# Four graph layers on one core: who fetches the rows of the two attentions over own logits

## The chip, the cores and the metric

One core of one Trainium2 chip runs the whole program in one launch. The metric is device time in microseconds (us) of one execution. The program has its own queue for each engine: TensorE (PE), VectorE (DVE), ScalarE (ACT), GpSimd (POOL) and SyncE (SP). DMAs here are issued from SyncE (plain ones) and from POOL (indirect ones, which gather rows by an index).

## The reference, cut to what matters

A graph has N = 5000 nodes with 128 features and E = 85,000 edges, sorted by the node that they end at (`dst`). Four layers follow each other, each behind a layer norm and a ReLU and with a residual addition: a mean over neighbours with a linear map, an edge network, two graph attentions of 16 heads whose logits are sums of a node's own logits, and one attention of two heads by dot products.

```python
def _gat_conv(x, src, dst, W, a_src, a_dst, bias):      # twice
    xh = (x @ W).reshape(N, HEADS, HEAD_DIM)
    al_s = jnp.einsum('nhc,hc->nh', xh, a_src)
    al_d = jnp.einsum('nhc,hc->nh', xh, a_dst)
    e = jax.nn.leaky_relu(al_s[src] + al_d[dst], NEG_SLOPE)
    m = jax.ops.segment_max(e, dst, num_segments=N)
    ex = jnp.exp(e - m[dst])
    denom = jax.ops.segment_sum(ex, dst, num_segments=N)
    msg = xh[src] * (ex / (denom[dst] + 1e-16))[:, :, None]
    return jax.ops.segment_sum(msg, dst, num_segments=N).reshape(N, HID) + bias
```

Each layer so needs, for every edge, one row of a table at the edge's source node.

## The kernel before, in words

**Tiles and steps.** The edges are cut into T = 665 tiles of 128 edges, one edge on each partition. The nodes are cut into 40 blocks of 128. A *step* is one tile against one block of destination nodes: where a block of nodes ends inside a tile, the tile has two steps. There are 665 + 39 = 704 steps, in 88 groups of G = 8, and 84 groups of tiles. The steps' work is done with matmuls against one-hot matrices (`Ob`, `Ot`) that the first pass builds and stores.

**Passes.** The program is a chain of passes, one block of code each: `sum_pass`, `mlp_pass`, then `softmax_pass` three times (lines 1995 to 1999): twice of kind "gat", with own logits (table rows of 128 + 16 columns), once of kind "dot" (rows of 256 columns). A pass loops over the 88 groups on every engine; `sweep` (line 53) writes the first and the last turns out and puts the rest into a hardware loop of RING = 4 groups. After its groups a pass makes the next table from the sums (a *phase*, such as `GatToGat`), and SyncE stores it; no pass fetches before its table is stored.

**Two ways to fetch.** In the sum, edge and gat passes POOL fetches *tiles* (`fetch_tiles`, line 1231): one indirect DMA of 128 rows for each of the 665 tiles, into a ring of tiles. SyncE then copies the row block of each *step* from the ring of tiles into the ring of steps (`copy_rows`, line 1263), eight DMAs a group, after a wait for the tile (`landed`) and for the free place in the ring of steps. When they have landed it marks the group (`copied`, line 1281), and POOL waits for that mark before it fetches into a place again:

```python
for j in range(a, z):
    eng.dma_start(to[:, p.k, j, :], of[:, bass.ds(at[j], 1), :]...)   # line 1278
eng.wait_ge(*ring_rows[p.k](p.i))
eng.sem_inc(copied.sem, 1)
```

In the "dot" pass POOL fetches the rows of each of the 704 *steps* straight into the ring of steps `GT` (`fetch_groups`, line 1216), four groups deep; a place is free when the values of four groups ago are written (`values`, line 1807).

**Order of the work in a gat pass.** On SyncE a turn is the eight copies of a group and then three loads of the next group (lines 1326, 1331 and 1837). On VectorE a turn for group p begins with line 1758, then line 1723, the first use of the rows of group p + 1 (it waits for `ring_rows`), goes on with the running maxima, the addition of the sums of group p - 2 (line 1820), the logits' bounds and ends with the values of group p (line 1807). ScalarE writes the row indices of the group four ahead into `srcI` (line 1291, after that place's fetch has landed), stages the destination logits (line 1595), takes the exponentials and notes the maxima. TensorE has a turn's matmuls (lines 1656 to 1701). In the last turns VectorE also begins the softmax denominators (`shares_early_1`, line 893, ahead of line 1723 of the last group).

**The index table.** `srcT` holds the row indices in the order of the tiles. For the "dot" pass SyncE loads the order of the steps over it at the end of the second gat pass (line 1852), and ScalarE's "dot" turns wait for it (`src_loaded`, line 1886). In the gat passes POOL's fetch of the fourth group also waits for `parted` (line 1246), as the splitting of the logits uses a part of the same buffer as the ring of tiles.

Of the kernel before, what the change touches and what calls it, by code (L numbers as in the profile page):

```python
# [52 lines left out]
def sweep(eng, n, turn, early=0, late=0, tail=0):  # L53

    head = -(-late // RING) if late else 1
    last = (n - max(early, tail)) // RING
    for p in range(-early, head * RING):
        turn(Place(p // RING, p % RING, p, n))
    with eng.Fori(head, last) as i:  # L59
        for k in range(RING):  # L60
            turn(Place(i, k, i * RING + k, n))
    for p in range(last * RING, n + late):
        turn(Place(p // RING, p % RING, p, n))


def program(nc, x, src, dst, w0, b0, w_edge, w_node, b_node, w1, as1, ad1, b1, w2, as2, ad2, b2,
# [31 lines left out]
    with ctx:  # L98
# [74 lines left out]
        def by_tiles(w):  # L173

            size = RING * G * w
            return (rows_of_edges[:, 0:size].rearrange("p (r g w) -> p r g w", r=RING, g=G),
                    rows_of_edges[:, size:2 * size].rearrange("p (n w) -> p n w", w=w))
# [4 lines left out]
        def heads(ap, h):  # L182
            return ap.rearrange("p g (h c) -> p g h c", h=h)
# [1044 lines left out]
                    ).then_inc(ring_tiles[p.k].sem, 16)  # L1228
            sweep(eng, n, turn)

        def fetch_tiles(eng, table, hold=None):


            tables_stored(eng)
            to = by_tiles(table.shape[1])[1]

            def has_landed(p, many=G):
                eng.wait_ge(*ring_tiles[p.k](p.i, many - 1))
                eng.sem_inc(landed.sem, 1)

            def turn(p):
                is_int = isinstance(p.g, int)
                if not (is_int and p.g < RING):
                    eng.wait_ge(*copied(loaded(eng, "over", tiles_over, p.g - RING, 1, NG - 1, for_waits=True)[0]))
                    apart(eng)
                if is_int and p.g == RING - 1 and hold is not None:
                    eng.wait_ge(*hold(0))
                eng.wait_ge(*index(p.g))
                apart(eng)
                many = T - p.g * G if is_int and p.g == NT - 1 else G  # L1250
                for j in range(many):
                    eng.indirect_dma_start(  # L1252
                        out=to[:, p.k * G + j, :], out_offset=None, in_=table,
                        in_offset=bass.IndirectOffsetOnAxis(ap=srcI[:, p.k, j:j + 1], axis=0),
                    ).then_inc(ring_tiles[p.k].sem, 16)
                    if j == G // 2 and not (is_int and p.g == 0):
                        has_landed(p.plus(-1))
                if many < G:
                    has_landed(p.plus(-1))
                    has_landed(p, many)  # L1260
            sweep(eng, NT, turn, tail=1)
# [21 lines left out]
        def has_tiles(p):  # L1283

            return not isinstance(p.g, int) or 0 <= p.g + RING < NT
# [195 lines left out]
        def mlp_pass(table, phase):  # L1481
            with nc.Block() as block:
# [4 lines left out]
                @block.sync  # L1487
                def _(eng):
                    def turn(p):
                        if p.has(0):  # L1490
                            copy_rows(eng, p, D, prodded)
                        if p.has(1):
                            load_hots(eng, p.plus(1), (onehot32,), (turned32,))
                    sweep(eng, NG, turn, early=1)
                    phase.sync(eng)

                @block.scalar
# [62 lines left out]
        def softmax_pass(kind, table, h, phase, to_x=None):  # L1560
# [1 line left out]
            HG, C = h * G, D // h  # L1562
            VW = D + h
            f0 = 0 if gat else D
            step_rows = by_tiles(VW)[0] if gat else GT
            flatT = psT[:, :, :].rearrange("p g e -> p (g e)").bitcast(F32)
            logT, segR = flatT[0:HG, 0:P], flatT[:, P:P + HG]
            maxima = psS[:, 0:G * (h + 1)].rearrange("p (g w) -> p g w", g=G)
# [11 lines left out]
            def by_head(ap):  # L1580
                return ap.rearrange("p (g h) -> p g h", g=G)
# [135 lines left out]
                   .then_inc(parted.sem, 1)  # L1717

            def dve_prod(eng, p):
                eng.wait_ge(*(ring_rows if gat else ring_tiles)[p.k](p.i))  # L1720
                eng.wait_ge(*toedge(p.g))
                if gat:
                    eng.tensor_tensor(by_head(lg2[:, 0:HG]), dst_logits, step_rows[:, p.k, :, D:D + h], ALU.add)\
                       .then_inc(prodded.sem, 1)
                else:
                    eng.tensor_tensor(prod[:, :, :], psD[:, :, :], GT[:, p.k, :, 0:D], ALU.mult).then_inc(prodded.sem, 1)  # L1726
# [76 lines left out]
            def dve_values(eng, p):  # L1803
                eng.wait_ge(*factor(p.g))
                eng.wait_ge(*sums(p.g - 2))
                v = V[:, p.q, :, 0:VW].rearrange("p g (h c) -> p g h c", h=h)
                eng.tensor_tensor(v[:, :, :, 0:C], heads(step_rows[:, p.k, :, f0:f0 + D], h), wide(factors, C), ALU.mult)\  # L1807
                   .then_inc(values.sem, 1)

            def dve_add(eng, p):  # L1810
# [11 lines left out]
            with nc.Block() as block:  # L1822
                @block.gpsimd
                def _(eng):
                    if gat:
                        fetch_tiles(eng, table, parted)
                    else:
                        fetch_groups(eng, NG, table, values)
                    phase.gpsimd(eng)

                @block.sync
                def _(eng):
                    def load(p):
                        load_hots(eng, p, (nmax, onehot32), (toedge if gat else turned32, maxedge))
                        eng.wait_ge(*segmax(p.g - RING))
                        apart(eng)
                        eng.dma_start(first[0:HG, p.k, :], first_drams[h][bass.ds(p.g * HG, HG), :])\
                           .then_inc(ring_first[p.k].sem, 16)

                    def turn(p):  # L1840
                        if p.has(0):
                            copy_rows(eng, p, VW, values)
                        if p.has(1):
                            load(p.plus(1))

                    if gat:
                        sweep(eng, NG, turn, early=1)
                    else:
                        sweep(eng, NG, load)
                    if to_x == 3:  # L1850
                        eng.wait_ge(*index(NT - 1))
                        eng.dma_start(srcT[:, :], src_steps).then_inc(src_loaded, 16)
                    phase.sync(eng)

                @block.scalar
                def _(eng):
                    def turn(p):
                        if gat:
                            if has_tiles(p):
                                copy_tiles_index(eng, p.plus(RING))  # L1860
                        elif p.has(RING):
                            copy_index(eng, p.plus(RING))
                        if not gat and p.has(2):
                            turn_32(eng, p.plus(2))
                        if gat and p.has(3):
                            act_stage(eng, p.plus(3))
                        if p.has(1):
                            act_flags(eng, p.plus(1))
                        if p.has(0):
                            act_rescale(eng, p)  # L1870
                        if is_last(p):
                            if gat:
                                shares_early_exp(eng)
                            act_onehot32(eng, p)
                        if p.has(-1) and not is_last(p.plus(-1)):
                            act_empty(eng, p.plus(-1))
                        if p.has(0):
                            act_weight(eng, p)
                        if is_last(p):
                            act_empty(eng, p)  # L1880
                        if gat and p.has(0):
                            act_note(eng, p)
                        if p.has(0) and not is_last(p):
                            act_onehot32(eng, p)
                    if not gat:
                        eng.wait_ge(src_loaded, 16)
                    sweep(eng, NG, turn, early=2 * RING if gat else RING, late=1)
                    phase.scalar(eng)

                @block.tensor  # L1890
# [29 lines left out]
                def _(eng):  # L1920
# [52 lines left out]
                            dve_lastmax(eng, p.plus(1))  # L1973
                    sweep(eng, NG, turn, early=2, late=2)
                    phase.vector(eng)
            if gat:
                tiles_closed()
            else:
                index.close(NG)
            close((onehot32, toedge, prodded, logit, logitT, segmax, segT, flagged, lastmaxed,  # L1980
                   lastmax1ed, lastmax2ed, nmax, pens, tmaxed, resets, carried, forward, newMed, newM1ed, newM2ed, drop, rescale,
                   maxedge, belowed, bound, factor, weight, values, emptied, sums, scaled, added, *([staged, noted] if gat else [turned32])), NG)
            rows_closed(NG)
            phase.over()
            (parted if gat else queried).close(1)
            for k in range(RING):
# [37 lines left out]
```

## Time and profile before

| | |
|---|---|
| median of 3 runs | 5294.2 us (5290.39 to 5297.36) |
| the profiled execution | 5294.9 us |
| its span, first to last instruction | 5293.2 us |
| mean granted TensorE clock | 0.672 of full speed |
| busy: PE, DVE, ACT, POOL | 60%, 51%, 39%, 62% of the span |
| mean busy share of the DMA engines, in most of 40 slices | 0.5 |

The sums below are made against the profiled execution's 5294.9 us, of which 1.7 us lie outside the span. The rows below give times in us from the span's start, the duration, the engine and the line; square brackets hold the engine's idle time just before an operation and what ended it. "SPq" is SyncE's queue, whose DMA issues aren't counted as busy time.

### The profile page before, as it was taken

The numbers are of one execution on the slowest core, as the hardware profiler recorded it, in microseconds if no ns is written. First come the engines' busy times: TensorE is split into PE (matmuls) and PEld (weight loads), VectorE is DVE, ScalarE is ACT, GpSimd is POOL, SyncE is SP. The second block draws the span as 40 slices with busy tenths as digits, with TensorE's granted clock in tenths as the row PEclk, the third lists the DMA queues.
The fourth block names the chain that finished last, engine by engine and source line by source line (L and its number), as shares of the span: only waits on it lengthen the run. The fifth ranks groups of instructions, "written<-read, shape, count | busy, mean of one in ns | idle before, by whom it ended". The sixth has DMA issues, their size and how long they took to land. (4 is left out here: it accounts for less than half of the span.)

```text
span 5293.2 us, 123741 instructions
## 1 busy us (share of the span) xinstructions
PE 3175.7 (60%) x30010; PEld 2765.7 (52%) x30011; DVE 2697.7 (51%) x6422; ACT 2085.7 (39%) x6353; POOL 3301.5 (62%) x3487
## 2 busy tenths in 40 slices
PE   1555554255666666556666665566666667777775
PEld 0444443244555555455555554555555546766675
DVE  5222222132222222466666666666666687777777
ACT  1121111032333333355555554555555543333332
POOL 2767666326776675266666653766667537777775
PEclk9665655567777777565666667566666676777776
DMA  4545444234555554355555552555555524555553
GB/s 126 150 145 150 147 138 128 77 98 126 154 154 151 152 155 144 79 156 155 158 155 152 160 154 74 163 154 161 158 157 162 153 85 148 158 160 157 156 157 113
DMA packets 744335, 751.29 MB, mean 142 GB/s; under 512 B 133035, under 2 KB 564691, under 8 KB 744116
## 3 DMA queue, kind: packets, MB, share of 16 engines
q1 hardware_dynamic: 624840, 470.81, 28.6%
q0 software_dynamic: 119296, 278.50, 20.9%
q14 instruction: 156, 1.28, 0.1%
q8 instruction: 43, 0.70, 0.1%
HBM read 480.18 MB, written 73.24 MB: 105 GB/s over the span
## 5 line engine op out<-in xcount | busy, mean ns | idle before, releaser
L1252 POOL DMA_INDIRECT rows_of_edges<-table,srcI x2660 | 2546.4, 957 | 1532.7 <-issue 953.4
L1701 PE MATMUL psA<-V,O 128*128 128x144 f32 (+1 forms) x4176 | 979.7, 422 | 23.1 <-issue 14.9
L1701 PEld LDWEIGHTS psA<-V,O 128*128 128x128 f32 x4176 | 910.0, 312 | 30.3 <-issue 25.3
L1225 POOL DMA_INDIRECT rows_of_edges<-table,srcI x704 | 672.8, 956 | 258.1 <-issue 212.9
L1317 PE MATMUL psDS<-nodeQ,Ot 128*128 x2816 | 534.7, 358 | 324.7 <-ACT Ot L1309 316.5
L1317 PEld LDWEIGHTS psDS<-nodeQ,Ot 128*128 128x128 f32 x2816 | 476.6, 260 | 347.9 <-issue 344.7
L1358 PE MATMUL psA<-O,rows_of_edges 128*128 128x128 f32 x1408 | 326.3, 425 | 185.5 <-DMA rows_of_edges<-rows_of_edges 185.5
L1291 ACT COPY srcI<-srcT 128x8 int32 (+1 forms) x336 | 64.8, 195 | 939.7 <-DMA rows_of_edges<-table,srcI 911.4
L1637 ACT COPY psA<-consts 128x1296 f32<-128x1296 f32 (+1 forms) x261 | 314.6, 1205 | 289.5 <-DVE acc L1820 287.9
L1368 DVE TENSOR_TENSOR deg<-deg,psA 128x8 f32 x88 | 14.4, 164 | 795.4 <-PE psA L1358 795.4
L1622 ACT COPY nodeMS<-newM 128x16 f32 x1408 | 307.4, 218 | 276.1 <-ACT nodeMS L1622 224.2
L1358 PEld LDWEIGHTS psA<-O,rows_of_edges 128*128 128x128 f32 x1408 | 303.0, 327 | 190.4 <-issue 190.3
L1820 DVE TENSOR_TENSOR acc<-acc,psA 128x1296 f32 (+1 forms) x261 | 381.3, 1461 | 35.9 <-PE psA L1701 7.2
L1531 DVE TENSOR_TENSOR rows_of_edges<-psDS,rows_of_edges 128x1024 f32<-128x1024 f32 x88 | 107.7, 1224 | 569.4 <-DMA rows_of_edges<-rows_of_edges 511.7
L1807 DVE TENSOR_TENSOR V<-rows_of_edges,psA 128x1024 f32<-128x1024 f32 x264 | 321.5, 1218 | 144.8 <-ACT psA L1644 143.9
L1679 PE MATMUL psDS<-lastmax,Ob 128*128 128x17 bf16 (+1 forms) x6336 | 208.2, 172 | 299.5 <-DVE lastmax L1754 218.6
L1679 PEld LDWEIGHTS psDS<-lastmax,Ob 128*128 128x128 bf16 x6336 | 189.2, 102 | 328.8 <-issue 328.3
L1687 PE MATMUL psDS<-newM,Ot 128*128 128x16 bf16 (+1 forms) x6336 | 212.8, 174 | 245.5 <-DVE newM L1793 243.0
L1687 PEld LDWEIGHTS psDS<-newM,Ot 128*128 128x128 bf16 x6336 | 194.6, 100 | 313.2 <-DVE newM L1793 306.6
L1669 PE MATMUL psT<-ident,seg 128*128 128x128 f32 (+1 forms) x264 | 100.0, 379 | 358.5 <-DVE seg L1742 353.8
L1627 ACT ACTIVATE resc<-diff 128x16 f32<-128x16 f32 (+1 forms) x264 | 55.6, 211 | 617.2 <-DVE acc L1816 571.6
L1601 ACT CAST O<-Ob 128x1024 f32<-128x1024 bf16 x264 | 273.7, 1037 | 1.2 <-PE psA L1701 1.2
(256 smaller groups left out, 5199.4 us busy)
## 6 DMA issues: line engine op xcount, KB each, us to landing
rows_of_edges<-rows_of_edges SPq DMA_DIRECT2D x1408, 72.0 KB
rows_of_edges<-rows_of_edges SPq DMA_DIRECT2D x1408, 64.0 KB
Ob<-onehots SPq DMA_DIRECT2D x352, 256.0 KB
Ot<-onehots_turned SPq DMA_DIRECT2D x352, 256.0 KB
rows_of_edges<-table,srcI POOLq DMA_INDIRECT x3364
onehots<-Ob SPq DMA_DIRECT2D x88, 256.0 KB
onehots_turned<-Ot SPq DMA_DIRECT2D x88, 256.0 KB
first<-first_dram SPq DMA_DIRECT2D x176, 64.0 KB
```

Of the source, the lines that this page charges most:

```text
L1225: eng.indirect_dma_start(out=GT[:, p.k, j, 0:table.shape[1]], out_offset=None, in_=table, in_offset=bass.IndirectOffsetOnAxis(ap=srcI[:, p ...
L1252: eng.indirect_dma_start(out=to[:, p.k * G + j, :], out_offset=None, in_=table, in_offset=bass.IndirectOffsetOnAxis(ap=srcI[:, p.k, j:j + ...
L1317: ins = eng.matmul(psD[:, j, :], Ot32[:, p.q, j, :], at_block(nodeQ, b[j], D), start=True, stop=True)
L1358: return eng.matmul(to, rows, hot, start=False, stop=last, skip_group_check=True)
L1601: eng.copy(O[:, p.q, :, :], Ob[:, p.k, :, :]).then_inc(onehot32.sem, 1)
L1622: eng.copy(at_block(nodeM, b[j], h), by_step(newM[:, p.q, 0:HG])[:, :, j]).then_inc(noted.sem, 1)
L1637: eng.copy(last_places if is_last(p) else places, consts[:, 0:1, :].unsqueeze(1).to_broadcast([P, 3, 3, VW]))\
L1679: ins = eng.matmul(maxima[:, j, :], Ob[:, p.k, j, :], part, start=n == 0, stop=n == 2)
L1687: ins = eng.matmul(edge_max[:, j, :], Ot[:, p.k, j, :], part, start=n == 0, stop=n == 2)
L1701: ins = eng.matmul(to, O[:, p.q, j, :], V[:, p.q, j, 0:VW], start=False, stop=j == G - 1, skip_group_check=True)
L1807: eng.tensor_tensor(v[:, :, :, 0:C], heads(step_rows[:, p.k, :, f0:f0 + D], h), wide(factors, C), ALU.mult)\
L1820: eng.tensor_tensor(to, to, last_places if is_last(p) else places, ALU.add).then_inc(added.sem, 1)
```

## The change

The two gat passes fetch by steps with `fetch_groups`, as the "dot" pass does, and SyncE's copies are gone from them. VectorE reads `GT` and waits for the fetch itself. ScalarE writes the indices of all 88 groups, in the order of the steps, and `srcT` is loaded over at the end of the edge network's loop. The sum and edge passes stay as they are.

```diff
-        def fetch_tiles(eng, table, hold=None):
+        def fetch_tiles(eng, table):
...
-                if is_int and p.g == RING - 1 and hold is not None:
-                    eng.wait_ge(*hold(0))
...
                     sweep(eng, NG, turn, early=1)
+                    eng.wait_ge(*index(NT - 1))
+                    eng.dma_start(srcT[:, :], src_steps).then_inc(src_loaded, 16)
                     phase.sync(eng)
...
-            step_rows = by_tiles(VW)[0] if gat else GT
...
             def dve_prod(eng, p):
-                eng.wait_ge(*(ring_rows if gat else ring_tiles)[p.k](p.i))
+                eng.wait_ge(*ring_tiles[p.k](p.i))
...
-                    eng.tensor_tensor(by_head(lg2[:, 0:HG]), dst_logits, step_rows[:, p.k, :, D:D + h], ALU.add)\
+                    eng.tensor_tensor(by_head(lg2[:, 0:HG]), dst_logits, GT[:, p.k, :, D:D + h], ALU.add)\
...
-                eng.tensor_tensor(v[:, :, :, 0:C], heads(step_rows[:, p.k, :, f0:f0 + D], h), wide(factors, C), ALU.mult)\
+                eng.tensor_tensor(v[:, :, :, 0:C], heads(GT[:, p.k, :, f0:f0 + D], h), wide(factors, C), ALU.mult)\
...
                 @block.gpsimd
-                    if gat:
-                        fetch_tiles(eng, table, parted)
-                    else:
-                        fetch_groups(eng, NG, table, values)
+                    fetch_groups(eng, NG, table, values)
...
                 @block.sync
-                    def turn(p):
-                        if p.has(0):
-                            copy_rows(eng, p, VW, values)
-                        if p.has(1):
-                            load(p.plus(1))
-
-                    if gat:
-                        sweep(eng, NG, turn, early=1)
-                    else:
-                        sweep(eng, NG, load)
-                    if to_x == 3:
-                        eng.wait_ge(*index(NT - 1))
-                        eng.dma_start(srcT[:, :], src_steps).then_inc(src_loaded, 16)
+                    sweep(eng, NG, load)
...
                 @block.scalar
-                        if gat:
-                            if has_tiles(p):
-                                copy_tiles_index(eng, p.plus(RING))
-                        elif p.has(RING):
+                        if p.has(RING):
                             copy_index(eng, p.plus(RING))
...
-                    if not gat:
-                        eng.wait_ge(src_loaded, 16)
-                    sweep(eng, NG, turn, early=2 * RING if gat else RING, late=1)
+                    eng.wait_ge(src_loaded, 16)
+                    sweep(eng, NG, turn, early=RING, late=1)
```

The counts that are closed behind a pass change with it.

## Rows read from the trace of the kernel before

**Rows 1.** Busy time in stretches: the two gat passes, engines, TensorE's clock, DMA share, GB/s.

```profile
2200.00:3227.00 1027.00, 604.95 (x7920) 543.95 (x7920) 656.76 (x1687) 562.19 (x2199) 652.86 (x678) 0.61 0.54 150
3274.00:4285.00 1011.00, 598.75 (x7920) 540.68 (x7920) 661.88 (x1691) 568.29 (x2199) 649.04 (x678) 0.62 0.55 152
```

**Rows 2.** Instructions of line 1278 (SyncE's copies): who waited for them, us, times.

```profile
  DVE lg L1723: 416.7, 157
```

**Rows 3.** SyncE's queue in order of time, second gat pass: start, us.

```profile
3612.59 5.25 SPq L1278 DMA_DIRECT2D rows_of_edges<-rows_of_edges  x8
...
3623.29 5.25 SPq L1278 DMA_DIRECT2D rows_of_edges<-rows_of_edges  x8
```

**Rows 4.** VectorE in order of time, same stretch: line 1723 in two groups.

```profile
3608.61 0.29 DVE L1723 TENSOR_TENSOR lg<-psDS,rows_of_edges 128x128 f32<-128x128 f32 x1 [3.40 <-DMA rows_of_edges<-rows_of_edges]
...
3619.34 0.29 DVE L1723 TENSOR_TENSOR lg<-psDS,rows_of_edges 128x128 f32<-128x128 f32 x1 [1.85 <-DMA rows_of_edges<-rows_of_edges]
```

**Rows 5.** Instructions of line 1252 (POOL's fetches by tiles): what POOL waited for.

```profile
  SPq L1281: 339.2, 92
```

**Rows 6.** Busy time of line 1252 alone in the two gat passes (POOL, count).

```profile
2200.00:3227.00 1027.00, 642.37 (x665) 0.61 0.54 150
3274.00:4285.00 1011.00, 638.47 (x665) 0.62 0.55 152
```

**Rows 7.** POOL in order of time: the gat passes' first fetches, "dot"'s first and last.

```profile
2200.09 1.17 POOL L1252 DMA_INDIRECT rows_of_edges<-table,srcI  x1 [106.63 <-issue]
...
3273.71 1.23 POOL L1252 DMA_INDIRECT rows_of_edges<-table,srcI  x1 [18.40 <-issue]
...
4354.69 1.69 POOL L1225 DMA_INDIRECT rows_of_edges<-table,srcI  x1 [43.95 <-DMA table<-rows_of_edges]
...
5240.64 0.95 POOL L1225 DMA_INDIRECT rows_of_edges<-table,srcI  x1 [0.30 <-issue]
```

**Rows 8.** POOL in order of time, second gat pass: one longer fetch.

```profile
3599.02 1.12 POOL L1252 DMA_INDIRECT rows_of_edges<-table,srcI  x1 [0.31 <-issue]
```

**Rows 9.** VectorE in order of time: two groups near the second gat pass's end.

```profile
4206.45 0.29 DVE L1723 TENSOR_TENSOR lg<-psDS,rows_of_edges 128x128 f32<-128x128 f32 x1
...
4214.95 0.29 DVE L1723 TENSOR_TENSOR lg<-psDS,rows_of_edges 128x128 f32<-128x128 f32 x1
```

**Rows 10.** ScalarE in order of time, first gat pass, end of four groups of its loop.

```profile
2642.24 0.20 ACT L1291 COPY srcI<-srcT 128x8 int32 x1 [1.85 <-issue]
2646.13 1.16 ACT L1595 COPY stageD<-nodeD 128x48 bf16 x8 [3.69 <-issue]
```

**Rows 11.** VectorE in order of time: the second gat pass's first values.

```profile
3311.25 1.21 DVE L1807 TENSOR_TENSOR V<-rows_of_edges,psA 128x1024 f32<-128x1024 f32 x1
```

**Rows 12.** VectorE in order of time: "dot"'s last group uses its rows.

```profile
5244.13 1.23 DVE L1726 TENSOR_TENSOR rows_of_edges<-psDS,rows_of_edges 128x1024 f32<-128x1024 f32 x1 [1.01 <-DMA rows_of_edges<-table,srcI]
```

**Rows 13.** VectorE in order of time: ends of both gat passes, last addition 1820.

```profile
3189.11 0.29 DVE L1723 TENSOR_TENSOR lg<-psDS,rows_of_edges 128x128 f32<-128x128 f32 x1 [3.95 <-DMA rows_of_edges<-rows_of_edges]
...
3200.45 0.28 DVE L1723 TENSOR_TENSOR lg<-psDS,rows_of_edges 128x128 f32<-128x128 f32 x1
...
3225.62 1.50 DVE L1820 TENSOR_TENSOR acc<-acc,psDS 128x1296 f32 x1
...
4257.72 0.29 DVE L1723 TENSOR_TENSOR lg<-psDS,rows_of_edges 128x128 f32<-128x128 f32 x1 [0.47 <-DMA rows_of_edges<-rows_of_edges]
...
4283.49 1.50 DVE L1820 TENSOR_TENSOR acc<-acc,psDS 128x1296 f32 x1
```

**Rows 14.** Instructions of line 1852: ns min/median/max on the queue, when.

```profile
L1852 SPq DMA_DIRECT2D srcT<-src_steps x1: 339/339/339, 4257.8 to 4257.8; - x1
```

**Rows 15.** VectorE in order of time, first gat pass: two groups at ScalarE's gap.

```profile
2460.99 0.29 DVE L1723 TENSOR_TENSOR lg<-psDS,rows_of_edges 128x128 f32<-128x128 f32 x1 [1.95 <-DMA rows_of_edges<-rows_of_edges]
...
2471.64 0.29 DVE L1723 TENSOR_TENSOR lg<-psDS,rows_of_edges 128x128 f32<-128x128 f32 x1
```

**Rows 16.** ScalarE in order of time, second gat pass, the last dozen groups begin.

```profile
4137.48 0.20 ACT L1291 COPY srcI<-srcT 128x8 int32 x1 [13.74 <-DMA rows_of_edges<-table,srcI]
```

More of the change, by code:

```diff
@@ L1975, in _ @@
                     phase.vector(eng)
[L1976 to L1979, printed above, removed]
+            index.close(NG)
             close((onehot32, toedge, prodded, logit, logitT, segmax, segT, flagged, lastmaxed,
@@ L1982, in softmax_pass @@
                    maxedge, belowed, bound, factor, weight, values, emptied, sums, scaled, added, *([staged, noted] if gat else [turned32])), NG)
-            rows_closed(NG)
+            for k in range(RING):
+                for c in (ring_tiles, ring_hot, ring_hotT):
+                    c[k].close(NG // RING)
             phase.over()
```

## The prediction, on record before the run

> **What bounds the kernel now.** I read the busy time by stretches first, then who waits for SyncE's copies, then SyncE's queue and VectorE in order of time. The two attention passes over own logits (below: the two passes) take the stretches 2200 to 3227 and 3274 to 4285 us [rows 1], 11.7 and 11.5 us for each of 88 groups. In them every engine is idle a third of the time or more, and the DMA engines show a mean busy share of 0.54 and 0.55 [rows 1], so neither one engine's work nor the 16 DMA engines' throughput sets the pace. What does is a queue. VectorE's first operation of a group (line 1723) waits 416.7 us in total, in 157 of 176 groups, for the copies that SyncE issues at line 1278 [rows 2]. SyncE issues eight copies in 5.25 us, and the next eight start 10.70 us after the first [rows 3]: the other 5.45 us are its wait for the last copy to land, three loads of the next group, and the reads of its registers. VectorE's groups follow at the same distance, 3619.34 - 3608.61 = 10.73, with 3.40 and 1.85 us of waiting for copies [rows 4]. POOL isn't the pacer: it waits for SyncE's mark at line 1281 for 339.2 us over the four passes that have it [rows 5].
>
> **The change, part by part.** *Copies removed.* 704 copies a pass leave SyncE's queue, with the wait for their landing; what is left there are three loads a group that no longer stand behind copies. VectorE then waits for the fetch itself.
>
> *Fetches added.* POOL fetches 704 steps a pass in place of 665 tiles, 39 more, straight into the ring that VectorE reads. A fetch lasts 642.37 / 665 = 0.966 us in the first of the passes and 638.47 / 665 = 0.960 in the second [rows 6], and 0.30 us pass between two [rows 7], so 704 fetches take 704 x 1.266 = 891.2 and 704 x 1.260 = 887.1 us, 10.1 us a group. The third attention already works in this manner: its 704 fetches run from 4354.69 to 5240.64 + 0.95 = 5241.59, 886.9 us [rows 7], at the same 10.1. I take the passes' own values, since rows of 144 columns are what will be fetched. If the longer first fetch of a group went away, every step would cost 0.95 + 0.30 = 1.25 us [rows 7], 880.0 a pass and 18 us less in all: the lower end. The upper end takes two of eight fetches at 1.12 + 0.30, as one in each group now is [rows 8]: 704 x 1.2925 = 909.9, 42 us more in all.
>
> *What may be late next.* POOL sets the pace only if the rest can turn a group in under 10.1 us. Near the second pass's end two groups without any wait for copies are 4214.95 - 4206.45 = 8.50 apart [rows 9], with all of VectorE's, ScalarE's and TensorE's work of a group in it. In the loop of the first pass ScalarE also stands still for 1.85 and 3.69 us with nothing to wait for, at the end of its four groups [rows 10]; that makes (4 x 8.50 + 5.54) / 4 = 9.9, still under 10.1, but not by much. I take POOL.
>
> *The shorter lead.* A fetch may start when the values of four groups ago are written (line 1807); before, a ring of tiles stood ahead of the ring of steps. POOL needs the first release after four groups, 40.3 us. In the slower start the first values are done at 3311.25 + 1.21 = 3312.46, 38.8 us after the first fetch [rows 11], and that with copies in their way, which go. In the steady state, when the rows of group g + 1 land, POOL is 2.5 us into group g + 2, so it reaches group g + 4 after 2 x 10.1 - 2.5 = 17.7 us; the values of g are written in the turn that begins at that landing, within 8.50 us. Some 9 us are to spare, so the release costs nothing; without that cover it would add what it lacks to each group.
>
> *The end of a pass.* The last rows are used 5244.13 - 5241.59 = 2.5 us after the last fetch [rows 7, 12]. The last group's first operation came 11.34 us after the one before without waiting for copies [rows 13], as the first part of the softmax denominators stands between them, 1.3 us more than 10.1; from it to the end of the last addition it is 3227.12 - 3200.45 = 26.7 and 4284.99 - 4257.72 = 27.3 us [rows 13]. Now the passes run from 2200.09 to 3227.12 and from 3273.71 to 4284.99, 1027.0 and 1011.3 us. POOL's own work after its fetches waits for an addition that is later than the last fetch in either form. So nothing new stands in its way.
>
> *The load of the index table.* It moves from the end of the second pass on SyncE to the end of the edge network's loop: one DMA, 0.34 us on the queue [rows 14]. It delays the first stores of the table by that; the last store waits for its unit and sets the pass's end, so I put it at nothing. Without that cover it costs 0.34 us, and the same 0.34 leaves the second pass. ScalarE copies indices for 88 groups in place of 84, in turns that have 1.5 us to spare. In the small, the hold on POOL at the fourth group goes, which it reached with the event long past.
>
> *The sum.* First pass: 2200.09 + 891.2 + 2.5 + 1.3 + 26.7 = 3121.8 in place of 3227.1, 105.3 less. Second: 3273.71 + 887.1 + 2.5 + 1.3 + 27.3 = 4191.9 in place of 4285.0, 93.1 less. Nothing else moves. The profiled execution took 5294.9 us (span 5293.2), 0.7 above the median of 5294.2: 5294.9 - 198.4 = **5096.5 us**.
>
> *A rule against it.* While VectorE works beside them, the fetches keep a mean of 0.960 to 0.966 us, with a longer one, such as that of 1.12 us, about once a group [rows 6, 8]. The Trainium skill, page "SBUF — State Buffer", section "Who interferes with whom", says that VectorE in a two-port mode locks GpSimd out of the ports it shares, by which a fetch issued from POOL stalls where a copy issued from SyncE does not. By that rule the 704 fetches would stall beside VectorE and the time would be that of rival B; by the rows the sum stands as it is, for the same operations already run beside the same fetches, and the trace agrees with the rule in the longer fetches at most.
>
> **The rivals.** *A: the arithmetic binds.* If the chain through VectorE, ScalarE and TensorE needs more than 10.1 us a group in the loop, the gain is cut. For it: in the first pass two groups stand 2471.64 - 2460.99 = 10.65 apart and the second of them waited for no copy [rows 15], as such a gap of ScalarE's falls there [rows 10]. Against it: one group in four, and 8.50 elsewhere [rows 9]. At 10.65 for each of 87 distances, 926.6 us, from first rows 12.6 us after the first fetch, with the 1.3 us and the end as above: ends at 3167.3 and 4241.5, 59.8 and 43.5 less, **5192 us**.
>
> *B: fetches slow down, and it gets slower.* Place: POOL's 704 fetches, beside a denser VectorE. It decides where 704 spacings and the 30.5 us of the end exceed the passes of now: 1.416 us in the first, 1.393 in the second, in place of 1.26. For it: fetches of 1.12 us exist [rows 8]. The rule of the Trainium skill's page "SBUF — State Buffer" above speaks for more of them. Against it: the means of 0.966 and 0.960 hold under the same operations [rows 6]. If all took 1.12 + 0.30, a pass is 999.7 + 30.5 = 1030.2, 3 and 19 more: **5317 us**.
>
> *C: POOL was the pacer already.* Then 39 more fetches cost 39 x 1.26 = 49 us a pass, **5393 us**. For it: in the last dozen groups it is, as ScalarE waits 13.74 us for a fetch to land before it can write the next indices [rows 16]. Against it: POOL's waits for SyncE [rows 5], and VectorE's for copies in nearly all other groups [rows 2].
>
> **How the numbers follow.** The forecast has a chance of 0.84: the third attention shows the form at the same 10.1 us, and only the 1.6 us between 8.50 and 10.1 have to hold. A has 0.10, B 0.04, C 0.02. The range runs from 5075 (the lower end of the fetches, and without the 1.3 us twice) to 5145 (the upper end, and one gap of 5.5 us of ScalarE's that nothing covers); it leaves out A, B and C and a little of the forecast's own, under 2 in 10. About 0.2% is what a measurement of this kernel can tell from no change. The forecast and A lie below that: 0.93 for faster with something taken off for what I don't see; 0.02 for the same; 0.05 for slower.
>
> **What would show it.** Right: both passes near 920 us from the first fetch to the last addition; fetches 1.26 us apart without waits for values; VectorE waiting at line 1723 for the DMA from the table, a little over 1 us in most groups, and no copies in these passes. A step is wrong if POOL waits for line 1807 in the steady state (the lead), if fetches last over 1.1 us (B), or if VectorE waits for ScalarE or TensorE and not for rows (A). The prediction falls if the two passes together shrink by less than 150 or more than 220 us, or if the time goes elsewhere, in the third attention or between the passes.

## The result, and the profile after

The changed kernel takes 5101.97 us (median of 8 runs, 5098.19 to 5106.65) against 5295.6 for the kernel before (8 runs beside it): ratio 0.9634 [0.9623, 0.9644]. The forecast was 5096.5 us, with a range from 5075 to 5145; the profiled execution took 5102.6 (span 5100.6), 6.1 more than the forecast.

Some line numbers differ from those of the kernel before: POOL's fetch by steps is still line 1225 (by tiles: 1250), VectorE's first use of a group's rows is 1722, the values 1806, the addition of the sums 1819, ScalarE's index copy (now the one by steps) 1301 and its staging 1594.

Busy time by stretches, the two passes from their first fetch to their last addition (columns: the stretch, its length, then PE, PEld, DVE, ACT, POOL, the granted clock, DMA share, GB/s), to be held against [rows 1]:

```profile
2199.21:3123.50 924.29, 596.42 (x7920) 542.90 (x7920) 659.60 (x1687) 561.43 (x2203) 690.79 (x716) 0.63 0.41 113
3170.60:4091.90 921.30, 595.57 (x7920) 539.17 (x7920) 668.56 (x1691) 570.75 (x2203) 687.12 (x716) 0.64 0.41 114
```

The passes have shrunk from 1027.0 and 1011.3 us to 924.3 and 921.3. The busy times of PE, PEld, DVE and ACT are those of before within some 10 us, and the granted clock is about as it was (0.63 and 0.64 for 0.61 and 0.62): the same work stands closer together. POOL has 38 us more in each, and the DMA share has fallen from 0.54 to 0.41, as the copies are gone.

The same view for line 1225 alone, first pass, second pass, "dot", to be held against [rows 6]:

```profile
2199.21:3123.50 924.29, 680.89 (x704) 0.63 0.41 113
3170.60:4091.90 921.30, 676.98 (x704) 0.64 0.41 114
4161.50:5050.00 888.50, 673.22 (x704) 0.73 0.51 156
```

A fetch takes 680.89 / 704 = 0.967 and 0.962 us, as before. POOL in order of time, second pass: its first and its last fetch, and between them a release by the values that cost nothing (0.30 us is the ordinary gap):

```profile
3170.61 1.16 POOL L1225 DMA_INDIRECT rows_of_edges<-table,srcI  x1 [18.46 <-issue]
...
3607.29 0.94 POOL L1225 DMA_INDIRECT rows_of_edges<-table,srcI  x1 [0.30 <-DVE V L1806]
3608.54 0.94 POOL L1225 DMA_INDIRECT rows_of_edges<-table,srcI  x1 [0.30 <-issue]
...
4060.89 0.94 POOL L1225 DMA_INDIRECT rows_of_edges<-table,srcI  x1 [0.30 <-issue]
```

So 704 fetches fill 4061.83 - 3170.61 = 891.2 us, and in the first pass, whose last starts at 3093.43, 895.2. VectorE in order of time, where [rows 4] were read before, then the ends of the two passes as in [rows 13]:

```profile
3608.67 0.29 DVE L1722 TENSOR_TENSOR lg<-psDS,rows_of_edges 128x128 f32<-128x128 f32 x1 [1.61 <-DMA rows_of_edges<-table,srcI]
...
3618.76 0.29 DVE L1722 TENSOR_TENSOR lg<-psDS,rows_of_edges 128x128 f32<-128x128 f32 x1 [1.78 <-DMA rows_of_edges<-table,srcI]
...
3097.55 0.28 DVE L1722 TENSOR_TENSOR lg<-psDS,rows_of_edges 128x128 f32<-128x128 f32 x1
...
3122.01 1.50 DVE L1819 TENSOR_TENSOR acc<-acc,psDS 128x1296 f32 x1
...
4065.14 0.28 DVE L1722 TENSOR_TENSOR lg<-psDS,rows_of_edges 128x128 f32<-128x128 f32 x1
...
4090.37 1.50 DVE L1819 TENSOR_TENSOR acc<-acc,psDS 128x1296 f32 x1
```

These two groups stand 10.09 us apart, each first operation after 1.6 to 1.8 us of waiting for the table's rows. Who waited for line 1225, and what it waited for (us, times), over the three attentions:

```profile
  issue: 799.3, 2073
  DVE V L1806: 11.9, 39
...
  DVE lg L1722: 269.5, 154
```

The 39 idle times put down to the values are 0.30 us each, the gap that stands ahead of every fetch. Inside the two passes POOL is held back by nothing; VectorE waits for it in 154 of 176 groups.

### The profile page after: what moved, and what is told of

The parts are those of the page before. It is cut to its first block, busy times and chain, and to the rows that moved or that the text cites. A ratio compares the mean times of both kernels' runs of the same rounds, so it can differ in the third digit from the quotient of the medians.

```text
span 5100.6 us, 118598 instructions
## 1 busy us (share of the span) xinstructions
PE 3165.0 (62%) x30010; PEld 2767.6 (54%) x30011; DVE 2706.7 (53%) x6422; ACT 2087.7 (41%) x6361; POOL 3379.1 (66%) x3565
## 4 chain that ended last, share of the span: by engine, by line
POOL 34%; issue 19%; SPq 8%; DVE 5%; DMA 5%; PE 2%; ACT 2%; ACTq 1%; POOLq 0%; DVEq 0%
POOL rows_of_edges L1225 32%; SPq L1276 5%; DMA rows_of_edges<-rows_of_edges 3%; POOL rows_of_edges L1250 2%; DMA rows_of_edges<-table,srcI 2%; SPq L200 1%; DVE acc L1819 1%; ACT nodeMS L1621 1%; SPq L1324 1%; DVE V L1806 0%; ACTq L200 0%; SPq L1329 0%; PE psA L1700 0%; DVE Ot L883 0%; ACT acc L662 0%
## 5 line engine op out<-in xcount | busy, mean ns | idle before, releaser
L1225 POOL DMA_INDIRECT rows_of_edges<-table,srcI x2112 | 2031.1, 962 | 811.2 <-issue 799.3
L1250 POOL DMA_INDIRECT rows_of_edges<-table,srcI x1330 | 1265.6, 952 | 766.5 <-issue 416.3
L1315 PE MATMUL psDS<-nodeQ,Ot 128*128 x2816 | 547.7, 365 | 326.6 <-ACT Ot L1307 318.4
L1315 PEld LDWEIGHTS psDS<-nodeQ,Ot 128*128 128x128 f32 x2816 | 488.7, 266 | 349.9 <-issue 346.6
L1289 ACT COPY srcI<-srcT 128x8 int32 (+1 forms) x168 | 32.4, 196 | 812.7 <-DMA rows_of_edges<-table,srcI 810.1
```

The costliest lines, as they stand in the source:

```text
L1225: eng.indirect_dma_start(out=GT[:, p.k, j, 0:table.shape[1]], out_offset=None, in_=table, in_offset=bass.IndirectOffsetOnAxis(ap=srcI[:, p ...
L1250: eng.indirect_dma_start(out=to[:, p.k * G + j, :], out_offset=None, in_=table, in_offset=bass.IndirectOffsetOnAxis(ap=srcI[:, p.k, j:j + ...
L1315: ins = eng.matmul(psD[:, j, :], Ot32[:, p.q, j, :], at_block(nodeQ, b[j], D), start=True, stop=True)
```

## The experiments

The theory: POOL's fetches, about 1.27 us apart, are now the pace of both passes, and before it was SyncE's queue of copies that waits for its own landing. The rivals: the gain is less DMA traffic; the arithmetic is the pace; the shorter lead costs something. Each median is set against that of the kernel before, taken beside it; 0.9634 of the latter stands for the changed kernel there. Line numbers in the rows are those of each kernel.

**One pass alone.** The kernel before, with the second of the passes by steps; the index table is loaded over at the end of the first.

```diff
-            step_rows = by_tiles(VW)[0] if gat else GT
+            by_step_rows = to_x is not None
+            step_rows = GT if by_step_rows else by_tiles(VW)[0]
...
-                    if to_x == 3:
+                    if to_x is None:
...
-                        if gat:
+                        if not by_step_rows:
```

> Only the second of the two passes fetches by steps; the first keeps its ring of tiles and its copies. If each pass has its own pacer, as the theory says, the first stays at 1027 us from the first fetch to the last addition, the second falls from 1011 to 921, and the time is 5295 - 90 = 5205 us. If the gain came from something the two share (code placement, the clock, the end of the program), the first pass moves too, or the second falls by much more or less than 90.

Measured: 5198.15 against 5285.32, ratio 0.9834 [0.9817, 0.985], 87 us less. From the first fetch at 3268.9 to the end of the last addition (4187.47 + 1.50) the second pass takes 920.1 us; the first, left by tiles, runs from 2193.4 to 3219.79 + 1.50 = 3221.3, 1027.9 us as before. That is close to the 5205 and 921 us expected: the passes gain each for itself, as the sum had it.

**The traffic put back.** The changed kernel, and SyncE issues eight copies a group again, of 112 columns (56 KB) where the old ones had 144 (72 KB), into columns of `GT` that nobody reads; POOL waits for them only four groups later.

```diff
+                            for j in range(G):
+                                eng.dma_start(GT[:, p.k, j, VW:2 * D], GT[:, p.k, j, 0:2 * D - VW])\
+                                   .then_inc(ring_rows[p.k].sem, 16)
```

> The changed kernel with SyncE's eight copies a group put back in both passes, as traffic alone: 112 of 144 columns, into columns that nobody reads, so that no engine's arithmetic waits for them. Theory (SyncE's queue stood on the path, not the DMA engines): SyncE has the time, the DMA share goes back up by about 0.1, and the time stays within 0.4% of the changed kernel's 5102 us. Rival (the copies' traffic cost the time): four fifths of the 194 us come back, about 5255 us.

Measured: 5095.54, ratio 0.9639 [0.9623, 0.9655], the changed kernel's own within the intervals. POOL's fetches alone by stretches:

```profile
2195.40:3118.80 923.40, 677.44 (x704) 0.63 0.57 157
3165.00:4086.20 921.20, 673.70 (x704) 0.65 0.57 158
```

The DMA share is back at 0.57 and the rate at 157 GB/s, both above those of before [rows 1], the fetches last no longer, and the passes are as short as without the copies. The gain wasn't traffic. What is left is the order: copies that VectorE had to wait for, on a queue that awaited them before it went on. The late mark below tests the queue's part in that.

**POOL made slower.** The changed kernel with one memset of unused columns of `GT` on POOL behind each group's fetches.

```diff
+                    eng.memset(GT[:, p.k, :, more:2 * D], 0.0).then_inc(filled.sem, 1)
```

> The changed kernel with one more operation of POOL's a group in the two passes, a memset of 128 x 896 in columns that nobody reads, some 1.0 to 1.4 us with its gap. Theory (POOL's issue is the pace): every group gets longer by just that, 176 x 1.0 to 1.4 = 176 to 246 us more, 5280 to 5350 us. Rival (the arithmetic of 8.5 to 9.9 us a group, or the release, is the pace and POOL has time to spare): under 40 us more.

Measured: 5214.76, ratio 0.9864 [0.9848, 0.9881], about 123 us slower than the changed kernel, below the 176 to 246 expected. POOL and VectorE in order of time, second pass:

```profile
3603.23 0.95 POOL L1226 DMA_INDIRECT rows_of_edges<-table,srcI  x1 [0.30 <-issue]
3604.17 0.87 POOL L1234 MEMSET rows_of_edges<- 128x896 f32 x1
3605.20 0.95 POOL L1226 DMA_INDIRECT rows_of_edges<-table,srcI  x1 [0.17 <-POOL rows_of_edges L1234]
...
3616.67 0.29 DVE L1731 TENSOR_TENSOR lg<-psDS,rows_of_edges 128x128 f32<-128x128 f32 x1 [2.55 <-DMA rows_of_edges<-table,srcI]
...
3627.31 0.29 DVE L1731 TENSOR_TENSOR lg<-psDS,rows_of_edges 128x128 f32<-128x128 f32 x1 [2.49 <-DMA rows_of_edges<-table,srcI]
```

The memset begins where the fetch ends, without the 0.30 us gap, and 0.17 follow it: from fetch to fetch 1.02 us pass in place of 0.30. That is 0.72 a group, 0.72 x 176 = 127 us, and 123 were measured. Nearly all that is put on POOL comes out at the end, so POOL is the pace. The cost of the memset with its gap was put at 1.0 to 1.4 us and is 0.72; the theory stands.

**A lead of three groups.** The changed kernel, but in the two passes POOL waits for the values of three groups ago, not four.

```diff
-                eng.wait_ge(*release(p.g - RING))
+                eng.wait_ge(*release(p.g - lead))
...
+                    fetch_groups(eng, NG, table, values, RING - 1 if gat else RING)
```

> The changed kernel, but in the two passes a fetch may start only when the values of three groups ago are written, not four. Theory (four leave some 9 us to spare, so three leave about -1): two turns then have to hold 10.1 of fetching, 2.5 of landing and up to 8.5 of arithmetic, 21.1 us, 10.55 a group: 0.4 more in each of 176 groups, 70 us, 5170 us; the first pass with its gaps on ScalarE loses more than the second. Rival (the release already binds at four): a third more for each group, some 13.5 us, 5700 us. Rival (values come far earlier than a turn's end): no change.

Measured: 5176.9, ratio 0.9793 [0.9776, 0.9809], some 85 us slower than the changed kernel. What POOL's line 1225 waited for:

```profile
  issue: 847.5, 2083
  DVE V L1806: 52.9, 29
```

With four groups of lead nothing is lost, with three some 85 us are, where 70 were expected. The forecast's "9 us to spare" lacks 10.1 - 9 = 1.1 a group then, 194 us at most over 176 groups. The loss came to 0.5 a group, and not evenly: from the first fetch to the last addition the first pass takes 2194.31 to 3176.64, 58.0 us more than in the changed kernel, the second 3223.28 to 4166.34, 21.8 more. POOL in order of time, twice in the first pass and once in the second:

```profile
2527.62 0.95 POOL L1225 DMA_INDIRECT rows_of_edges<-table,srcI  x1 [2.85 <-DVE V L1806]
...
2604.79 0.95 POOL L1225 DMA_INDIRECT rows_of_edges<-table,srcI  x1 [1.87 <-issue]
...
3620.32 0.94 POOL L1225 DMA_INDIRECT rows_of_edges<-table,srcI  x1 [1.88 <-issue]
```

In the first pass POOL waits for the values about once in four groups, for 1.2 to 3.4 us, some 5 us after the end of a gap of ScalarE's (2522.37 ahead of the first of these rows). In both passes seven idle times of 1.8 to 1.9 us, put down to issue, add some 11 us a pass; the changed kernel has none of them, and what makes them is open. The four groups are enough, with not a whole group in hand.

**Seven fetches for eight.** The changed kernel, and in the two passes POOL fetches seven of a group's eight steps; the eighth uses the rows that lie in its place.

```diff
-                for j in range(G):
+                for j in range(many):
...
+                    fetch_groups(eng, NG, table, values, G - 1 if gat else G)
```

> The changed kernel with seven fetches a group in the two passes; the eighth step's rows are left as they lie, so 88 steps of each pass work on other rows. Theory: POOL then needs 8.9 us a group and something else binds: 8.5 to 8.9 in the second pass, about 9.8 in the first, where ScalarE has its gap of 5.2 us every four groups; the second pass falls by some 105 us, the first by some 30, and the time is about 4965 us. Rival (POOL isn't the pace, the groups stand at 10.1 for another reason): within 0.4% of 5102 us.

Measured: 4924.28, ratio 0.9298 [0.9283, 0.9312], some 178 us below the changed kernel and 41 below the 4965 expected. The fetches alone by stretches, both passes from first fetch to last addition:

```profile
2197.77:3056.67 858.90, 594.11 (x616) 0.66 0.41 114
3103.30:3913.30 810.00, 592.86 (x616) 0.67 0.44 121
```

The second pass is 111.3 us shorter: 88 fetches at 1.266 are 111.4, so POOL is the pace even at 7 x 1.266 = 8.9 us a group, and the arithmetic keeps up there, with little to spare: over both passes VectorE waits for rows in only 32 of 176 groups. The first is only 65.4 shorter, though more than the 30 expected. There four groups in VectorE's order of time stand 8.87, 12.26, 8.30 and 8.43 apart without one wait for rows:

```profile
2622.47 0.29 DVE L1724 TENSOR_TENSOR lg<-psDS,rows_of_edges 128x128 f32<-128x128 f32 x1
2631.34 0.29 DVE L1724 TENSOR_TENSOR lg<-psDS,rows_of_edges 128x128 f32<-128x128 f32 x1
2643.60 0.28 DVE L1724 TENSOR_TENSOR lg<-psDS,rows_of_edges 128x128 f32<-128x128 f32 x1
2651.90 0.29 DVE L1724 TENSOR_TENSOR lg<-psDS,rows_of_edges 128x128 f32<-128x128 f32 x1
2660.33 0.29 DVE L1724 TENSOR_TENSOR lg<-psDS,rows_of_edges 128x128 f32<-128x128 f32 x1
```

That is 37.86 / 4 = 9.5 us a group: rival A, as far as it exists. In the first pass it lies 0.7 us under the changed kernel's 10.17 (895.2 / 88), in the second more than 1.2 under.

**The other way to help the queue.** The kernel before, but in the two passes SyncE awaits and marks the landing of a group's copies one group later.

```diff
-            eng.wait_ge(*ring_rows[p.k](p.i))
-            eng.sem_inc(copied.sem, 1)
...
+                if not (isinstance(p.g, int) and p.g == 0):
+                    was = p.plus(-1)
+                    eng.wait_ge(*ring_rows[was.k](was.i))
+                    eng.sem_inc(copied.sem, 1)
```

> The kernel before the change, with tiles and copies, but in the two passes SyncE awaits the landing of a group's copies one group later, behind the issue of the next copies, and marks it then. Nothing else moves. Theory (SyncE's queue is the pace, 10.7 us of which some 1.9 are the wait for the landing): SyncE needs 8.8 to 9.2 us a group, and POOL's 665 fetches of tiles, 9.5 a group, come to set the pace: passes of about 880 to 910 us and a time of 5030 to 5080 us, under both kernels. Rival (the landing of the copies is on the path whoever waits for it, or traffic is): no change from 5295 us.

Measured: 5158.59, ratio 0.9738 [0.9725, 0.9751], 138 us less than before and 56 above the changed kernel. Passes of 880 to 910 us were expected; they take 957.4 and 942.6. In the middle of the second pass groups mostly stand 9.1 to 10.2 us apart; towards its end they fall into step with something else. ScalarE, POOL, then VectorE in order of time there:

```profile
3991.83 0.20 ACT L1301 COPY srcI<-srcT 128x8 int32 x1 [13.61 <-DMA rows_of_edges<-table,srcI]
...
4010.36 0.94 POOL L1252 DMA_INDIRECT rows_of_edges<-table,srcI  x1 [10.27 <-SPq L1288]
...
4021.85 0.20 ACT L1301 COPY srcI<-srcT 128x8 int32 x1 [11.64 <-DMA rows_of_edges<-table,srcI]
...
4007.19 0.28 DVE L1733 TENSOR_TENSOR lg<-psDS,rows_of_edges 128x128 f32<-128x128 f32 x1
...
4027.26 0.28 DVE L1733 TENSOR_TENSOR lg<-psDS,rows_of_edges 128x128 f32<-128x128 f32 x1
```

The wait for landing was most of the cost, since moving it alone gives back 138 of the 194 us. But, by the code, the tiles run ahead of the steps by less and less (counted in groups) as 39 tiles have two steps, and POOL then waits 10.27 us for the late mark, ScalarE 11.64 for the fetch that follows, and the group takes 20.07. Each pass has three such groups of 20 to 24 us, so this ending accounts for about 30 us a pass. The steps have no second ring and no such ending.

**The same two ways in the edge network's pass.** The changed kernel, once with the late mark there, its code as above, once with its rows fetched by steps (the index table loaded over one pass earlier).

```diff
-                            copy_rows(eng, p, D, prodded)
+                            copy_rows(eng, p, D, prodded, late=True)
```

> The changed kernel, and in the edge network's pass alone SyncE awaits and marks the landing of a group's copies one group later. Theory (a fetch costs POOL 1.257 us there too, and the pass of 665 tiles is held back by the queue that waits for its own copies): 665 x 1.257 = 836 us from the first fetch at 1213.7, so fetches end near 2050 in place of 2092, about 40 us less, some 5060 us. Rival (the lockstep between the late mark and ScalarE's index copies near the pass's end, seen in the gat passes with the late mark, eats it): fetches end after 2075 and the time is 5080 to 5105 us.

```diff
-                    fetch_tiles(eng, table)
+                    fetch_groups(eng, NG, table, prodded)
...
-                            copy_rows(eng, p, D, prodded)
...
-                            copy_tiles_index(eng, p.plus(RING))
+                            copy_index(eng, p.plus(RING))
```

> The changed kernel, and the edge network's pass too fetches by steps; the index table is loaded over one pass earlier. If POOL at 1.257 us a fetch sets the pace wherever steps are fetched: 10.05 us a group, against 10.15 now; the 84th group's rows are used at about 2070 in place of 2090, and the last four groups go at the pace of the phase's work (20 us each) as now: 20 us less, about 5082 us. If the edge pass isn't tied to POOL by steps (arithmetic, other loads): no less than now, 5102 us or more.

Measured: 5047.54, ratio 0.9547 [0.9531, 0.9563], with the late mark, and 5073.6, ratio 0.9596 [0.958, 0.9612], by steps; 0.9634 is outside both intervals. Beside 5285.09 they are 44 and 18 us faster than the changed kernel, close to the 40 and 20 that were expected. The last fetch of the pass, first with the late mark, then by steps (POOL in order of time), and two groups by steps, 10.12 apart (VectorE in order of time):

```profile
2048.82 0.95 POOL L1250 DMA_INDIRECT rows_of_edges<-table,srcI  x1 [0.30 <-issue]
```

```profile
2096.82 0.95 POOL L1225 DMA_INDIRECT rows_of_edges<-table,srcI  x1 [0.30 <-issue]
```

```profile
1627.08 1.23 DVE L1530 TENSOR_TENSOR rows_of_edges<-psDS,rows_of_edges 128x1024 f32<-128x1024 f32 x1 [7.69 <-DMA rows_of_edges<-table,srcI]
1637.20 1.23 DVE L1530 TENSOR_TENSOR rows_of_edges<-psDS,rows_of_edges 128x1024 f32<-128x1024 f32 x1 [7.77 <-DMA rows_of_edges<-table,srcI]
```

Here the order of the two ways is turned round: 665 tiles beat 704 steps once the queue doesn't hold POOL back. With the late mark the last fetch starts at 2048.82 where the changed kernel's starts at 2091.79, and the gap between two fetches of the pass never exceeds 0.32 us. By steps it starts 48.0 us later, about what 39 fetches cost (39 x 1.257 = 49.0). Only 26 us of that reach the time; in both versions VectorE's last groups of the pass stand 20 to 23 us apart. The slow ending that the late mark had in the other two passes didn't come here; why is open. The version with the late mark in the edge pass beats both kernels.

## Why the prediction came out as it did

*The bound* (SyncE's queue) held: the late mark in the old kernel alone takes 138 us off, and the traffic put back costs nothing. One support of it was thinner than it looked: of POOL's 339.2 us of waiting for SyncE's mark [rows 5], only 88.6 and 45.4 lie in the two passes. *The next bound* (POOL) held: POOL waits for nothing, a memset on it comes out nearly in full at the end, and fetches taken away shorten the second pass by their full price. VectorE's wait for rows, put at a little over 1 us, is 269.5 / 154 = 1.75.

*The sum* missed by 6.1 us, and the term that was mis-sized is the distance of the fetches, 1.266 and 1.260. It measured 895.2 / 704 = 1.272 and 891.2 / 704 = 1.266, 4.0 and 4.1 us more a pass. Of that about 1 us a pass is the fetch itself (0.967 and 0.962 for 0.966 and 0.960). The rest is the gap between two fetches: (891.2 - 676.98) / 703 = 0.305, read as 0.30 from a single row with two decimals [rows 7], and 0.005 x 704 is 3.4 us.

*The end* was a little shorter: from the last fetch to the last group's first operation 3.2 and 3.3 us where 2.5 + 1.3 = 3.8 were put, and from there to the end of the last addition 26.0 and 26.7 for 26.7 and 27.3. So a pass is 924.3 and 921.3 for 921.7 and 918.2. Between the passes, and in the third attention, no place differs by more than 1 us, and the load of the index table moved without a cost that shows.

*The lead* held: no release is waited for in the two passes of the changed kernel, and a group less of it costs 85 us.

*What may be late next* was put at 9.9 us a group in the first pass, at four times 8.50 and ScalarE's gap; with seven fetches it showed 9.5. The group at the gap took 12.26 us there, 3.8 more than 8.50, where 5.54 had been put; that the rest lies beside other work wasn't tested. In the changed kernel the gap is taken in, but visible: about every fourth of VectorE's groups in the first pass waits for no row, such as the one at 2598.27. ScalarE in order of time:

```profile
2590.13 0.20 ACT L1301 COPY srcI<-srcT 128x8 int32 x1 [1.65 <-issue]
2593.91 1.16 ACT L1594 COPY stageD<-nodeD 128x48 bf16 x8 [3.59 <-issue]
```

*The rivals.* A isn't reached, with 0.7 us to go in the first pass. C falls with the sign. B fell too: the fetches last 0.967 and 0.962 us beside a VectorE that is now busy 71% and 73% of the stretch instead of 64% and 65%, and 83 and 81 of 704 last over 1.0 us where 68 and 72 of 665 did. By the rule of the Trainium skill's page "SBUF — State Buffer", section "Who interferes with whom", POOL's fetches would stall beside VectorE's two-port modes; the trace shows hardly more of it after than before. Which of VectorE's operations work in such a mode, no run here shows.

## What to carry to other kernels

A queue that issues transfers and then waits for their landing before it issues the next ones has a period of issue plus the wait for landing; with every engine a third idle, look for it in who waits for that queue. Try moving the wait alone as well as moving the work: in the edge pass it gave 44 us against 18, in the two attention passes 138 against 194. What a detour by a second ring buys is counted in fetches: it is worth keeping where the fetching engine is the pace (39 fetches less), and only if its mark doesn't hold that engine back. And where a term is multiplied by 704, take it from a long stretch, (end - start) / count, not from one row of two decimals.

## What the runs showed of the hardware that was not expected

A fetch by index costs POOL the same whether the DMA engines are 0.41 or 0.57 busy (0.967 and 0.962 us, with the copies put back 677.44 / 704 = 0.962 and 0.957). The Trainium skill's page "Perfetto Trace Analysis", section "DMA Instruction — SWDGE (GPSIMD)", says that such a row ends when the descriptors are written and not when the data have moved; the trace agrees.

Between two fetches POOL stands still for 0.305 us, between a fetch and a memset not at all, so that a memset of 0.864 us costs 0.72.

ScalarE's idle time at the end of four groups, put down to issue, is 1.65 + 3.59 us in the first pass and about half of that in the second (1.75 + 0.88 at 3601.55), with the same lines of code. What makes the difference is open.
